# Building the attention stacks of the first sequence on TensorE, and scoring two heads in one product

### What does this kernel compute?

```python
# per sequence: 256 tokens, width 256, 16 heads of 16, float32
h   = mha(ln(x), ln(x), ln(x), Wq1, Wk1, Wv1, Wo1, causal=True)   # layer A
a   = mha(h, ctx, ctx, Wq2, Wk2, Wv2, Wo2, causal=False)          # layer B
x   = x + a
# feed-forward: 8 experts, the two with the largest gate scores count
s   = ln(x) @ W_gate + b_gate;  w = top2(s) spread over 8 experts
x   = x + sum_e w[:, e] * (relu(ln(x) @ W1[e] + b1[e]) @ W2[e] + b2[e])
```

### What was edited?

First part: for sequence 0 in layer A the stacks no longer come from DMAs. ScalarE builds 16 selection matrices of 128 by 128 from the identity (in the place of the last two experts' up weights, which come later), and eight new jobs (`sk` 0 to 3 and `sq` 0 to 3) multiply the compact parts by them: each job is four products of 256 columns into one PSUM bank, evicted straight into the stack. An `sk` bank is evicted by ScalarE (upper 64 rows, head 0 of the pair) and VectorE (lower 64 rows); an `sq` bank by ScalarE (even) or VectorE (odd). The fourth rows get -1 from a bias column. The early jobs, loads and splits are put in another order. Sequence 1 and layer B keep their DMAs. Second part: in all four units a score product takes one block of 128 queries and the keys of both heads of a stack, 2 x 256 columns (2 x 128 for the first block in layer A, where later keys are masked).

```diff
-BOTH_HALVES = (0, 1)
+BOTH_HALVES = (1,)
-WARM_AFTER = {-19: 6, -3: 8, 3: 1, 4: 1, 5: 1, 6: 1, 7: 1, 8: 1}
+WARM_AFTER = {-19: 6, 6: 1, 7: 1, 8: 1}
 JOBS_AT = {
-    -19: [("xt", 0)], -5: [("k1", 0)], -4: [("k1", 1)], -3: [("q1", 0), ("q1", 1), ("v1", 0)],
-    -2: [("xt", 1), ("foldb", 0), ("fold", 0), ("k1", 2)], -1: [("k1", 3)], 1: [("q1", 2)], 2: [("q1", 3)], 3: [("v1", 1)],
+    -19: [("xt", 0)], -9: [("k1", 0)], -8: [("q1", 0)], -7: [("k1", 1)], -6: [("sk", 0)], -5: [("sk", 1)],
+    -4: [("sq", 0)], -3: [("sq", 1)], -2: [("q1", 1)], 0: [("sk", 2)], 1: [("sk", 3), ("xt", 1)], 2: [("sq", 2)],
+    3: [("sq", 3), ("k1", 2)], 4: [("k1", 3), ("v1", 0)], 5: [("q1", 2)], 6: [("q1", 3), ("foldb", 0), ("fold", 0)],
+    8: [("v1", 1)],
-POOL_SPLITS = {3, 5, ...}
+POOL_SPLITS = {2, 3, 5, ...}
-    -6: [2], 0: [3], 8: [4, 5, 6], 12: [7], ...
+    -12: [2], 6: [3], 9: [4, 5, 6], 12: [7], ...
-LOADS_AT = {-2: [3], 12: [4], ...}
+LOADS_AT = {12: [4], ...}            # load 3 is issued before the ticks
-LN1_STATS, LN1_NORM = -5, -3
-CTX_SPLIT = (3, 5)
+LN1_STATS, LN1_ROOT, LN1_NORM = -11, -10, 0
+CTX_SPLIT = (7, 10)

+                elif name in ("sk", "sq"):                     # TensorE
+                    ...
+                    pe.wait_ge(read["k1" if name == "sk" else "q1"], f + 1)
+                    for j in range(2):
+                        p = 2 * (number % 2) + j
+                        nc.tensor.matmul(g[:, j * S:(j + 1) * S], sel[:, base + p, :], staging[:, 0, f, :],
+                                         start=True, stop=False)
+                        last = nc.tensor.matmul(g[:, j * S:(j + 1) * S], sel[:, base + PAIRS + p, :],
+                                                staging[:, low, f, :], start=False, stop=True)
+                if name == "sk":                               # ScalarE
+                    nc.scalar.activation(stack_k[0][0:ROWS, stack_places(number), 0, :], g[0:ROWS], ACT.Identity,
+                                         bias=minus[0:ROWS, 0:1]).then_inc(high[name], 1)
+                elif name == "sq":
+                    nc.scalar.activation(stack_q[0][:, stack_places(number), :], g, ACT.Copy).then_inc(high[name], 1)
+                if name == "sk":                               # VectorE
+                    nc.vector.tensor_scalar(stack_k[0][ROWS:P, stack_places(number), 1, :], g[ROWS:P],
+                                            minus[ROWS:P, 0:1], None, ALU.add).then_inc(read[name], 1)
+                elif name == "sq":
+                    nc.vector.tensor_copy(stack_q[0][:, stack_places(number), :], g).then_inc(read[name], 1)

-                col = HALF * (h // HALF) + 4 * (h % 2) + h % HALF // 2
-                s = s_bank[g % 2]
+                col, c = HALF * (h // HALF) + h % HALF // 2, g % 2
+                s = s_bank[c]
-                nc.vector.tensor_tensor_reduce(out=s[:, 0:P], ..., accum_out=mx[q][:, 0, col:col + 1])
-                nc.vector.tensor_tensor_reduce(out=s[:, S:2 * S], ..., accum_out=mx[q][:, 1, col:col + 1])
+                keys = P * (c + 1)
+                for a in range(2):
+                    mine = s[:, keys * a:keys * (a + 1)]
+                    ins = nc.vector.tensor_tensor_reduce(out=mine, in0=mine, ...,
+                                                         accum_out=mx[q][:, c, col + PAIRS * a:col + PAIRS * a + 1])

-            def scores(g, c):
-                h, q = g % H, g // H % B
-                return nc.tensor.matmul(s_bank[g % 2][:, c * S:(c + 1) * S], stack_q[q][:, at(h), c * P:(c + 1) * P],
-                                        stack_k[q][:, at(h), h % 2, :], start=True, stop=True)
+            def scores(g):
+                h, u, q, c = g % H, g // H, g // H % B, g % 2
+                keys = P * (c + 1) if u < B else S
+                nc.tensor.matmul(s_bank[c][:, 0:2 * keys], stack_q[q][:, at(h), c * P:(c + 1) * P],
+                                 stack_k[q][:, at(h), :, 0:keys], start=True, stop=True).then_inc(s_done, 1)
```

More of the change, by code:

```diff
@@ L77 @@
 T_START = (13, 22, 30, 41, 58, 66, 75, 84)
-BOTH_HALVES = (0, 1)
+BOTH_HALVES = (1,)
+KEY_SEL, QUERY_SEL = 0, 8
+SEL_PLACES = 16
+T_BANKS = 5
+SEL_BANKS = {("sk", 0): T_BANKS, ("sk", 1): T_BANKS + 1, ("sq", 0): 3, ("sq", 1): 7,
+             ("sk", 2): T_BANKS, ("sk", 3): T_BANKS + 1, ("sq", 2): T_BANKS, ("sq", 3): T_BANKS + 1}
 WARM_UP = 27
-WARM_AFTER = {-19: 6, -3: 8, 3: 1, 4: 1, 5: 1, 6: 1, 7: 1, 8: 1}
+WARM_AFTER = {-19: 6, 6: 1, 7: 1, 8: 1}
 S_AT = {start + i: 8 * m + i for m, start in enumerate(S_START) for i in range(HALF)}
@@ L113 @@
 EARLY_SPLITS = 2
-POOL_SPLITS = {3, 5, 6, 7, 8, 9, 10, 13, 15, 17, 18, 19}
+POOL_SPLITS = {2, 3, 5, 6, 7, 8, 9, 10, 13, 15, 17, 18, 19}
 LOWS_LATER = 1
 SPLITS_AT = {
-    -6: [2], 0: [3], 8: [4, 5, 6], 12: [7], 15: [8], 18: [9], 20: [10], 21: [11], 27: [12], 29: [13], 32: [14],
+    -12: [2], 6: [3], 9: [4, 5, 6], 12: [7], 15: [8], 18: [9], 20: [10], 21: [11], 27: [12], 29: [13], 32: [14],
     34: [15], 38: [16, 17], 54: [18], 56: [19], 59: [20], 67: [21],
 }
-LOADS_AT = {-2: [3], 12: [4], 17: [5], 21: [6], 25: [7], 35: [8], 38: [9], 54: [10]}
-LN1_STATS, LN1_NORM = -5, -3
-CTX_SPLIT = (3, 5)
+LOADS_AT = {12: [4], 17: [5], 21: [6], 25: [7], 35: [8], 38: [9], 54: [10]}
+LN1_STATS, LN1_ROOT, LN1_NORM = -11, -10, 0
+MINUS_REST = -9
+CTX_SPLIT = (7, 10)
 GATE_SPLIT, B2_REST = 10, 13
@@ L141, in banks_of_jobs @@
     used, last, placed = [0, 1, 2], {}, []
-    for n, (t, _, _) in enumerate(JOBS):
+    for n, (t, name, number) in enumerate(JOBS):
+        if name in ("sk", "sq"):
+            bank = SEL_BANKS[name, number]
+            placed.append((bank, last.get(bank)))
+            last[bank] = n
+            continue
         if t >= FREE_TICK and len(used) == 3:
@@ L160, in y_count, with stack_places, stacks_read @@
     return (E + 1) * q + Y_ORDER[q].index((name, number)) + 1
+def stack_places(number):
+    first = 4 * (number % 2) + number // 2
+    return slice(first, first + 3, 2)
 def jobs_at(tick):
     return [(n, name, number) for n, (t, name, number) in enumerate(JOBS) if t == tick]
+def stacks_read(engine, high, read, name, count):
+    if name == "sk":
+        engine.wait_ge(high[name], count)
+        engine.wait_ge(read[name], count)
+    else:
+        engine.wait_ge(high[name], (count + 1) // 2)
+        if count // 2:
+            engine.wait_ge(read[name], count // 2)
 def evacuations(tick):
@@ L226, in build @@
         rden = sb("rden", [P, H], F32)
+        minus = sb("minus", [P, 1], F32)
         stats = sb("stats", [P, 2, 6], F32)
@@ L334, in fill_keys @@
                 q = u % B
-                sp.wait_ge(minus_set[q], 2)
+                if q:
+                    sp.wait_ge(minus_set[q], 2)
                 if u >= B:
@@ L384, in _ @@
             load_gate()
+            load_weights(3)
             for tick in TICKS:
                 for _, name, number in jobs_at(tick - 1):
-                    if name == "k1" and number % 2:
-                        fill_keys(number // 2)
-                    elif name in ("q1", "q2"):
+                    if (name, number) == ("k1", 3):
+                        fill_keys(1)
+                    elif name == "q2" or (name == "q1" and number >= 2):
                         fill_queries(unit("A" if name == "q1" else "B", number // 2), number % 2)
@@ L410, in set_blocks, with zero_half @@
                 nc.gpsimd.memset(staging_q[:, OFFSET].bitcast(F32), 0.0).then_inc(blocks_set, 1)
+            def zero_half(c):
+                nc.gpsimd.memset(stack_k[0][ROWS * (1 - c):ROWS * (2 - c), :, c, :].bitcast(F32), 0.0) \
+                    .then_inc(keys_zero, 1)
             def set_minus(q, c):
                 nc.gpsimd.memset(stack_k[q][:, :, c, :].bitcast(F32), 0.0).then_inc(zero_set, 1)
-                pool.wait_ge(zero_set, 2 * q + c + 1)
+                pool.wait_ge(zero_set, c + 1)
                 nc.gpsimd.memset(stack_k[q][ROWS * c:ROWS * (c + 1), :, c, :].bitcast(F32), -1.0) \
@@ L440, in _ @@
             set_blocks()
-            set_minus(0, 0)
+            pool.wait_ge(blocks_set, 1)
+            zero_half(0)
+            pool.wait_ge(keys_zero, 1)
+            zero_half(1)
+            pool.wait_ge(keys_zero, 2)
             pool.wait_ge(const_in, 2 * DMA_INC)
             root(ln1, 0)
-            set_minus(0, 1)
-            root(ln1, 1)
             nc.gpsimd.memset(val[0][:], 1.0).then_inc(val_set[0], 1)
@@ L448, in _ @@
             set_minus(1, 0)
-            set_minus(1, 1)
             for tick in TICKS:
+                if LN1_ROOT == tick:
+                    root(ln1, 1)
+                if MINUS_REST == tick:
+                    set_minus(1, 1)
                 for q in range(B):
@@ L488, in weight_high @@
                     keys_stacked(act, UNITS - 1)
+                if WEIGHTS[n] == ("up", E - 2):
+                    act.wait_ge(done["sk"], 4)
+                    act.wait_ge(done["sq"], 4)
```

(99 more changed lines are left out.)

14 lines of the change are left out of this document (9 added, 5 removed), and 4 rows, old and new, of the table LATE.

### What does the profiler show before the change?

One profiled execution on the slowest core, in us unless ns is written; L12 is line 12 of the kernel. 1 busy time (PEld: TensorE's weight loads), 2 busy tenths in 40 slices (PEclk: granted clock), 3 DMA queues, 4 the chain that ended last, 5 costly groups with the idle time before them and its releaser, 6 DMA issues.

```text
span 166.1 us, 3449 instructions; the slowest of 8 cores (161.0 to 166.1 us)
## 1 busy us (share of the span) xinstructions
PE 152.1 (92%) x1235; PEld 131.0 (79%) x1235; DVE 103.9 (63%) x323; ACT 92.7 (56%) x184; POOL 75.0 (45%) x89
## 2 busy tenths in 40 slices
PE   6999998488879999995999999999999999999991
PEld 5878887366658788854977677697999999999991
DVE  1368353999799937994569795412955855652443
ACT  3046161736867989542869675878443354635430
POOL 8748963795997965511300000114361514453410
PEclk9999999999999999998699999999999999999999
DMA  4998897587263636695271000000000000100001
GB/s 118 255 290 243 220 210 243 133 204 181 91 142 124 190 128 146 135 296 128 43 167 48 2 0 6 2 4 0 0 0 4 0 2 4 63 0 0 4 0 63
DMA packets 15708, 16.15 MB, mean 97 GB/s; under 512 B 1515, under 2 KB 14539, under 8 KB 15691
## 3 DMA queue, kind: packets, MB, share of 16 engines
q1 hardware_dynamic: 15611, 15.86, 36.1%
q10 hardware_dynamic: 80, 0.07, 0.1%
HBM read 7.98 MB, written 0.52 MB: 51 GB/s over the span
## 4 chain that ended last, share of the span: by engine, by line
PE 73%; DMA 10%; DVE 6%; SPq 4%; ACT 3%; issue 1%; ACTq 0%; POOL 0%; DVEq 0%; POOLq 0%
PE g_bank L810 21%; PE s_bank L810 11%; PE t_bank L986 8%; PE o_bank L1007 8%; PE s_bank L973 8%; PE o_bank L800 7%; DMA stack_q<-staging_q 4%; PE g_bank L818 4%; DMA raw_own<-in_w 3%; DMA stack_q<-mrow 3%; SPq L346 2%; PE g_bank L928 2%; SPq L362 2%; PE g_bank L934 1%; DVE s_bank L644 1%
## 5 line engine op out<-in xcount | busy, mean ns | idle before, releaser
L500 ACT ACTIVATE prob<-t_bank 128x384 f32<-128x384 f32 (+1 forms) x64 | 32.8, 543 | 10.7 <-PE t_bank L986 9.2
L973 PE MATMUL s_bank<-stack_k,stack_q 128*128 128x256 f32 x128 | 29.4, 314 | 5.5 <-DVE mx L644 4.5
L973 PEld LDWEIGHTS s_bank<-stack_k,stack_q 128*128 128x128 f32 x128 | 19.7, 193 | 11.8 <-issue 7.6
L986 PE MATMUL t_bank<-stack_q,stack_k 128*128 128x256 f32 x128 | 26.4, 296 | 2.5 <-DMA stack_q<-mrow 1.9
L986 PEld LDWEIGHTS t_bank<-stack_q,stack_k 128*128 128x128 f32 x128 | 19.6, 193 | 4.9 <-DMA stack_q<-mrow 2.3
L477 POOL TENSOR_TENSOR staging_q<-raw_own,staging_q 128x512 fp32r<-128x512 f32 x10 | 13.0, 1296 | 22.8 <-ACT staging_q L561 22.7
L637 DVE TENSOR_REDUCE mx<-s_bank 128x2 f32<-128x512 f32 x32 | 20.7, 685 | 2.3 <-PE s_bank L973 1.9
L810 PE MATMUL g_bank<-act_t,w_up 128*128 128x256 f32 x132 | 17.6, 283 | 0.0
L810 PEld LDWEIGHTS g_bank<-act_t,w_up 128*128 128x128 f32 x132 | 16.3, 188 | 0.7 <-issue 0.4
L406 POOL TENSOR_TENSOR rstd<-rstd,cst 128x2 f32<-128x2 f32 x4 | 3.1, 774 | 28.3 <-DVE rstd L619 27.3
L800 PE MATMUL o_bank<-staging_q 128*128 128x512 f32 x47 | 14.6, 454 | 1.4 <-POOL staging_q L410 1.4
(11 more groups left out here) (146 smaller groups left out, 290.7 us busy)
## 6 DMA issues: line engine op xcount, KB each, us to landing
stack_k<-w_down SPq DMA_DIRECT2D x24, 128.0 KB, 3.0
stack_q<-staging_q SPq DMA_DIRECT2D x8, 256.0 KB, 4.7
sums<-in_w SPq DMA_DIRECT2D x4, 512.0 KB, 5.3
raw_own<-in_w SPq DMA_DIRECT2D x4, 512.0 KB, 4.6
stack_q<-staging_q SPq DMA_DIRECT2D x16, 128.0 KB, 2.7
prob<-in_watt SPq DMA_DIRECT2D x3, 512.0 KB, 7.3
x_in<-in_x SPq DMA_DIRECT2D x2, 256.0 KB, 4.3
prob<-in_ctxT SPq DMA_DIRECT2D x1, 512.0 KB, 11.4
```

The costliest lines, as they stand in the source:

```text
L500: nc.scalar.activation(prob[:, h % HALF, low:], t_bank[n % 2][:, low:], ACT.Exp, scale=HD ** -0.5) \
L973: return nc.tensor.matmul(s_bank[g % 2][:, c * S:(c + 1) * S], stack_q[q][:, at(h), c * P:(c + 1) * P], stack_k[q][:, at(h), h % 2, :], st ...
L986: return nc.tensor.matmul(t_bank[n % 2][:, col:col + S], stack_k[u % B][:, at(h), h % 2, c * P:(c + 1) * P], stack_q[u % B][:, at(h), :], ...
```

### What were the times without the change?

| what | value |
|---|---|
| time, median of 3 runs (lowest to highest) | 166.88 us (166.79 to 167.72) |
| span of the profiled execution, slowest core | 166.1 us (cores from 161.0 to 166.1) |
| PE busy | 152.1 us (92%), 1235 products |
| DVE busy | 103.9 us (63%) |
| ACT busy | 92.7 us (56%) |
| POOL busy | 75.0 us (45%) |
| DMA moved | 16.15 MB, mean 97 GB/s |

### What happened to the run time?

Slower: a run takes 4.8% more time than it did.

The changed kernel takes 175.51 us (median of 5 runs, 174.05 to 176.45) beside 167.72 us for the kernel before in the same series: a ratio of 1.0479, with a 95% interval from 1.0435 to 1.0522. It is 7.8 us slower. In some executions of either kernel the cores of one die run at a lower clock and the time is longer: medians here are over all executions, ratios over the others. The profiled execution has a span of 172.2 us on its slowest core (166.1 before).

A forecast was written before the change was run, and what follows sets the result against it. The prediction took a chain through sequence 0's stacks as the bound up to the first score, then VectorE's row maxima, later TensorE. Gains of 2.3 and 1.5, so 3.8 us off 166.9, gave 163.1 us, 159.5 to 166.3 holding 8 in 10.

The forecast's parts named there:

- The change takes the ten DMAs off the path: Start of layer A, sequence 0: six key and four query stack DMAs no longer delay the first score, 6 us gained.
- first score near 17.5 us: Projection at 12.04 us, then three projections, four selection jobs and one eviction; first score 6 us before the earlier 23.39.
- The later part moves by about 2.3 us: After the first score: of the 6 us earlier start, about 2.3 us was to remain as a gain.
- 3.5 us of idle time ahead of the first score: VectorE, 10 to 30 us: of 9.1 us idle, some 3.5 would remain ahead of the first score.
- 3.3 us of new work: VectorE, 10 to 30 us: of 9.1 us idle, 3.3 net would go to new work.
- The 32 selection products ... replace zeros: TensorE at the start: selection products cost 4.3 us but take the place of products of zeros.
- 16 times 0.135 is 2.2 us, of which I count 1.5: Fused scores in layer A: 16 products half as wide save TensorE 2.2 us, 1.5 of it counted as gain.
- The way to be slower that I named: Ordered `sk` and `sq` evictions hold back sequence 1's projections; its DMAs and the experts' weight loads come late; about 168.8 us.

### Why was the prediction wrong?

I forecast 163.1 us and faster with a chance of 0.80; the kernel took 175.51 us beside 167.72, a ratio of 1.0479 (1.0435 to 1.0522).

The main cause of the slowdown: the first part removed a wait for DMAs that had been full of useful work, and that work went in between the heads, where every engine's queue is served in order. In the kernel before, TensorE did the second sequence's transposes, the folding of two weight matrices and a value projection while the ten stack DMAs were under way, and ScalarE did its weight splits and context copies in a pause before the first maxima. In the changed kernel all of it stands among the first sixteen heads. The first score came 6 us earlier, but the first transpose of maxima, which ends eight heads, came at 38.8 us instead of 33.6, and the next one 9.8 us after it instead of 7.2 (medians over the eight cores). Those 5.2 and 2.6 us are the whole loss; after them the two traces run alike (30.4 us each from the second to the fifth transpose).

- **"The change takes the ten DMAs off the path", first score near 17.5 us: right.** It came at 17.48 us.
- **"The later part moves by about 2.3 us" earlier: this is the step that failed.** I added up VectorE's busy and idle time over 10 to 30 us and took what was left as a shift. That bounds the time from below only if VectorE always has its next input, and two of the terms, 3.5 us of idle time ahead of the first score and 3.3 us of new work, came from no row. From 10 to 17.4 us VectorE was idle for only 0.6 us, and its work from 10 to 30 us grew by 4.1 us (10.89 to 15.02). After that it lacked input: from 23.6 to 29.8 us it was idle for 3.8 us, and from 29.8 to 39.45 us it worked 4.84 of 9.65 us, as the eighth head's product stood behind the folding products on TensorE, and its maxima behind the folding's eviction on VectorE. Moving only those two folding jobs to an earlier gap, with the same instructions, gave 170.53 us, and 33.8 us for the first transpose. Putting four jobs back ahead of the first head delayed the first score by 5 us and still brought the first transpose at 34.9 us; that kernel was 2.4% slower than the kernel before instead of 4.8%. An earlier start of the heads was worth nothing in any of these runs.
- **"The 32 selection products ... replace zeros": true, and not free.** While VectorE was full (5.77 of 6.20 us), TensorE worked 3.26 of 6.20 us; then its granted clock was 0.52 for 6.2 us, which is nearly all at the lower of its two levels, 1.2 GHz. In the kernel before, the same stretch has a granted clock of 1.00. Fourteen products of zeros in the gaps held the clock at 1.00 up to 29.8 us and brought the first transpose from 38.8 to 36.5 us and the time from 175.5 to 173.8 us. From a core's first score to its first transpose the changed kernel took 22.0 us on the three cores where the clock fell furthest and 19.3 us on the one core where it held; with the folding moved early it took 19.2 and 16.0 us. So the clock costs 2.6 to 3.2 us and the late folding 2.8 to 3.4 us. With both gone eight heads still took 16.0 us where the kernel before takes 9.5, which uses up the whole 6.4 us of the earlier start, so the 2.3 us that I hoped for did not come back either. The Trainium skill, "TensorE: Matmul & The Clock Gate", section "What's actually happening", says that "the default state is throttled, and activity releases the throttle"; the traces agree in so far as the clock fell, on seven of the eight cores, after the stretch in which TensorE worked half of the time, and stayed at 1.00 on all eight when zeros filled it.
- **A step that was missing: ScalarE.** I counted no work that moved on it. The context copies wait for the value projections, which now come after the heads' start; so one copy and three splits, about 2.3 us, fell between the first and the second transpose, ahead of the key evictions for which VectorE waits. ScalarE worked 6.49 us in that stretch instead of 3.98, VectorE about the same. The same copies and splits delayed in the kernel before, and nothing else changed, made the stretch 9.7 us instead of 7.2 and the kernel 170.82 us beside 167.95. That shows that this work, come late, is enough to cost the second piece. It was not shown the other way round: with the folding early and the splits put behind the key evictions, the changed kernel's stretch was still 9.4 us, as TensorE now waited 1.8 to 2.5 us for the DMA of the maxima, and the kernel took 172.59 us. The Trainium skill, "TensorE: Matmul & The Clock Gate", section "Architectural detail: the array is 16× 32×32, not 1× 128×128", says that ScalarE's and VectorE's queues are strictly first in, first out; the order of the rows on ScalarE in these traces agrees.
- **"16 times 0.135 is 2.2 us, of which I count 1.5": wrong by its whole size.** The fused scores alone gave 167.73 us beside 167.71, a ratio of 1.0035 (0.9989 to 1.0082). The work saved is real (150.7 us of busy TensorE instead of 152.1). That it does not show in the time fits the trace of the kernel before, where layer A's heads, the only ones with fewer columns, are paced by VectorE in the stretch looked at: 7.12 us busy in the 7.17 us between the first two transposes.
- **The way to be slower that I named** had the evictions of the selection banks hold back the second sequence and its DMAs, with 168.8 us. Half of it was right, the work that queues behind other work; but it was not the DMAs. In the changed kernel's slowest core TensorE waited for no stack DMA from the projections. Its waits for row maxima, 4.4 us, were no longer than in the kernel before (4.5 us); new were 1.8 us for VectorE's eviction of a projection, 1.1 us for the second sequence's norm and 1.9 us ahead of the later selection products. What came after the second transpose was not late beyond what the first two pieces had lost.

What the runs leave open: how much of the first piece the selection work itself costs. With the other jobs ahead of the heads 1.3 us of the 5.2 are left, net of a first score that comes 0.9 us earlier, and no run took the selection work away alone. No run both held the clock by zeros and moved the folding; the cores on which the clock held by itself stand in for it. Copies and splits on ScalarE were delayed together, so their shares in the second piece are not known, nor is why the DMA of the maxima came late once the splits stood behind the key evictions.

### What carries over to other kernels?

Before taking a wait off the path, list what every engine does during it: that work has to go somewhere, and between the steps of a pipeline with queues in order it costs the handovers as well as its own length. Measure such a change by when a group of steps ends, not by when its first step starts. A sum of busy times says what an engine could do at best, so look for the instructions that will stand ahead of the next critical one in each queue, on the engine that seemed idle too.

### What did the runs show of the hardware?

- A bank's eviction cut in halves by rows, one for ScalarE and one for VectorE, was no shorter than a whole one: 677 ns on ScalarE and 756 ns on VectorE for 64x512, beside 579 to 597 ns on ScalarE and 685 to 692 ns on VectorE for the query banks' 128x512. (The halves also add a column; the whole ones are plain copies.) Splitting rows between two engines about doubled the engine time spent.
- The same program on eight cores had the clock fall on some and not on others. With the folding jobs moved early, in the stretch from 23.6 to 29.8 us, the granted clock was 1.00 on cores 0, 3 and 5 and 0.55 and 0.60 on cores 2 and 6, and these took 3.2 us longer from the first score to the first transpose; in the changed kernel core 7 alone kept 1.00, and the other seven took 1.9 to 2.8 us longer than it. The slowest core sets the time.
- Products of zeros held the granted clock: it stayed at 1.00 up to 29.8 us on all cores with 14 of them in the gaps.
